# Dense experts of a mixture layer: one wait a unit among the next unit's up products, operands of 128 rows, weights loaded during routing

## The chip, the cores and the metric

The kernel runs on one core of one Trainium2 chip. The metric is the device time of one execution in microseconds (us), the median over several runs. A core has five engines that run side by side and wait for one another through semaphores: PE (TensorE, matrix products; each product first loads a stationary tile of weights into the array, shown as PEld), DVE (VectorE), ACT (ScalarE), POOL (GpSimd) and SP (SyncE, which issues the DMA transfers here). Operands lie in SBUF, with up to 128 rows (partitions); products land in eight banks of PSUM.

## The reference, cut to what matters

Two transformer layers run over 2048 tokens of width 128: window attention and a mixture of experts, then sparse attention with an MLP and a second mixture. The change touches the first mixture alone: 16 experts of hidden width 176 (as 128 + 48 rows), the best two for each token, at most 320 tokens an expert, and a shared expert that every token passes.

```python
logits = x_tokens @ router_w + router_b
vals, idx = jax.lax.top_k(softmax(logits), 2)          # then scaled to sum 1
...
def _mlp(h, wg, wu, wd):
    return jax.nn.silu(h @ wg) * (h @ wu) @ wd
return x + _mlp(x, sw_gate, sw_up, sw_down) + output_tokens
```

## The kernel before

The stages of the program stand one after another, each in a block of its own with a barrier of all engines at its end; each engine's instructions run in the order in which the code writes them. `route_top2` makes the table `weight` (token by expert, zero where an expert is not picked). `experts0` then computes every expert for every token, densely, and scales with that table.

`experts0` works in units. A unit is one expert on one block of 512 tokens; 17 experts (the shared one first, n = 0) times 4 blocks give 68 units, k = 17 b + n. For a unit PE makes three up products in float32 (`up`: L722 the first 128 gate rows, L723 the other 48 gate rows together with the other 48 up rows, L724 the first 128 up rows), and for n > 0 a product in bfloat16 that spreads the block's expert weights over all partitions (`spread_weight`, L734: `sel` and `w_t` have 48 rows, three bfloat16 parts of 16 experts each). ACT takes silu of the gate rows (L785 into s0, 128 rows; L786 into s1, 48 rows). DVE multiplies s1 and s0 with the spread weights (L819, L820), then with the up rows (L824 into h1, 48 rows; L827 into h0, 128 rows) and signals `h_ready`. PE makes the two down products (`down`: L742 from h0, 128 rows; L743 from h1, 48 rows), which add up over the 17 experts of a block in one bank. After a block PE transposes its sum (`turn_out`, L750) and DVE adds it to x (L832). A float32 product is two passes, so the trace shows it as x2.

The loop runs one unit ahead: in iteration k PE makes up(k + 1), then spread(k + 1), then down(k):

```python
for k in range(NB * N):
    if k + 1 < NB * N:
        up(k + 1)
    ...
    if k + 1 < NB * N:
        spread_weight(k + 1)
    down(k)
```

In the iterations with k a multiple of 17 (above 0) it is up(k + 1), turn_out, down(k), spread(k + 1). Ahead of the loop stand up(0), 16 transposes that turn the weight table (L759, in two rounds of 8 with ACT's copies L791 behind each round), and DVE's splitting of that table. SP loads all weights at the head of the stage, three transfers an expert (L709 to L711).

Of the kernel before, what the change touches and what calls it, by code (L numbers as in the profile page):

```python
# [23 lines left out]
P = 128  # L24
D = 128
# [564 lines left out]

def route_top2(nc, c, sem, ap, hn_t, weight, ps):

    EN = E0
    loaded, scored = sem("r_loaded"), sem("r_scored")
    step, shifted, exped, masked, counted = sem("r_step"), sem("r_shift"), sem("r_exp"), sem("r_mask"), sem("r_count")
    with ExitStack() as ctx:
# [38 lines left out]
        def _(dve):  # L635
# [11 lines left out]
            dve.memset(onesb[:], 1.0)  # L647
            dve.wait_ge(loaded, 32)
# [25 lines left out]
def experts0(nc, c, sem, ap, x, hn, hn_t, weight, ps):  # L674
# [5 lines left out]
    loaded = [sem(f"e_loaded{n}") for n in range(N)]  # L680
    step, split, sel_ready = sem("e_step"), sem("e_split"), sem("e_sel")
# [4 lines left out]
    with ExitStack() as ctx:  # L686
        def sb(name, shape, dt=F32):
            return ctx.enter_context(nc.sbuf_tensor(name, shape, dt))

        wgu, wd0, wd1 = sb("e_gu", [P, N, F0W]), sb("e_da", [P, N, D]), sb("e_db", [F0R, N, D])  # L690
        part, rest, parts = sb("e_part", [P, NT, E0], BF16), sb("e_rest", [P, NT, E0]), sb("e_parts", [P, NT, PARTS])
        w_t, sel = sb("e_wt", [PARTS, T], BF16), sb("e_sel", [PARTS, E0, P], BF16)
        pick = sb("e_pick", [PARTS, E0])
# [3 lines left out]
        h1 = [sb(f"e_h1{b}", [F0R, BLK]) for b in range(2)]  # L697
# [4 lines left out]
        def expert(n):  # L702
            return E0 if n == 0 else n - 1

        @block.sync
        def _(sp):
            for n in range(N):
                e = expert(n)
                sp.dma_start(wgu[:, n], ap["w_gu"][e]).then_inc(loaded[n], 16)  # L709
                sp.dma_start(wd0[:, n], ap["w_d0"][e]).then_inc(loaded[n], 16)  # L710
                sp.dma_start(wd1[:, n], ap["w_d1"][e]).then_inc(loaded[n], 16)  # L711

        @block.tensor
        def _(pe):
            def up(k):
                b, n = k // N, k % N
                if b == 0:
                    pe.wait_ge(loaded[n], 48)
                if k >= 2:
                    pe.wait_ge(h_ready, k - 1)  # L720
                o, r = ps[:, 3 * (k % 2):3 * (k % 2) + 3], hn_t[:, b * BLK:(b + 1) * BLK]
                pe.matmul(o[:, 0], wgu[:, n, 0:P], r, start=True, stop=True)  # L722
                pe.matmul(o[0:64 + F0R, 2], wgu[:, n, 2 * P:F0W], r, start=True, stop=True)  # L723
                pe.matmul(o[:, 1], wgu[:, n, P:2 * P], r, start=True, stop=True).then_inc(up_ready, 1)  # L724
# [12 lines left out]
            def down(k):  # L737
                b, n = k // N, k % N
                pe.wait_ge(h_ready, k + 1)
# [12 lines left out]

            up(0)
            pe.wait_ge(split, 1)
            for r in range(2):
                if r:
                    pe.wait_ge(w_taken, 2)
                for i in range(8):
                    last = pe.transpose(ps[0:PARTS, 6 + i // 4, (i % 4) * P:(i % 4 + 1) * P], parts[:, 8 * r + i],  # L759
                                        c["ident"][:])  # L760
                    if i % 4 == 3:
                        last.then_inc(w_turned, 1)
            pe.wait_ge(w_taken, 4)
            pe.wait_ge(sel_ready, 1)
            for k in range(NB * N):
# [12 lines left out]
        @block.scalar  # L778
        def _(act):
            def silu(k):  # L780
                act.wait_ge(up_ready, k + 1)
# [3 lines left out]
                act.activation(s0[k % 2][:], o[:, 0], ACT.Silu)  # L785
# [3 lines left out]
            for q in range(4):  # L789
                act.wait_ge(w_turned, q + 1)  # L790
                act.copy(w_t[:, q * BLK:(q + 1) * BLK], ps[0:PARTS, 6 + q % 2]).then_inc(w_taken, 1)  # L791
# [12 lines left out]
        def _(dve):  # L804
# [7 lines left out]
            def hidden(k):  # L812
                b, n = k // N, k % N
                dve.wait_ge(silu_done, k + 1)
                o = ps[:, 3 * (k % 2):3 * (k % 2) + 3]
                if n:
                    m = E0 * b + n - 1
                    dve.wait_ge(spread, m + 1)
                    dve.tensor_tensor(s1[k % 2][:], spread_bank[0:F0R], s1[k % 2][:], ALU.mult).then_inc(scaled, 1)  # L819
                    dve.tensor_tensor(s0[k % 2][:], spread_bank, s0[k % 2][:], ALU.mult).then_inc(scaled, 1)  # L820
                    dve.wait_ge(scaled, 2 * m + 1)
                if k >= 2:
                    dve.wait_ge(down_ready, k - 1)
                dve.tensor_tensor(h1[k % 2][:], o[64:64 + F0R, 2], s1[k % 2][:], ALU.mult)  # L824
                if n:
                    dve.wait_ge(scaled, 2 * m + 2)
# [16 lines left out]
            then(dve.tensor_tensor(pick[:], c["ident"][0:PARTS, 0:E0], c["ident"][0:PARTS, E0:2 * E0], ALU.add))  # L843
            then(dve.tensor_tensor(pick[:], pick[:], c["ident"][0:PARTS, 2 * E0:PARTS], ALU.add))
            dve.tensor_copy(sel[:], pick[:].unsqueeze(2).to_broadcast([PARTS, E0, P])).then_inc(sel_ready, 1)
# [1301 lines left out]
```

## Time and profile before

| | |
|---|---|
| median of 3 runs | 3924.51 us (3923.89 to 3927.15) |
| profiled execution | 3927.62 us, its span 3925.7 us |
| busy in the span | PE 80%, PE weight loads 33%, DVE 72%, ACT 62%, POOL 30% |
| experts stage | 492.66 us (its first DVE operation) to 858.91 us (its last) |

The span is the time from the first to the last instruction. The busy share of PE counts a product from start to modelled end, and since products are pipelined their modelled ends overlap the next one's start: the distance between the starts of two products tells what one costs. "PEclk" is the granted clock of TensorE, 1.00 for 2.4 GHz and 0.50 for 1.2 GHz. "idle before" a weight load is the time since the end of the load ahead of it.

### The profile page before, as it was taken

How to read it: one execution, taken by the hardware profiler on the slowest of the kernel's cores; microseconds unless marked ns; L12 is line 12 of the kernel's file. 1: busy time of each engine (PE TensorE's matmuls, PEld its weight loads, DVE VectorE, ACT ScalarE, POOL GpSimd, SP SyncE). 2: the span in 40 equal slices, each digit the busy share in tenths (PEclk: the TensorE clock that was granted, in tenths of full speed). 3: DMA queues.
4: the chain of work that ended last, by engine and by line, in shares of the span. 5: the costliest groups of instructions: out<-in, count | busy, mean ns of one | idle time of the engine just before them, and what ended most of it. 6: DMA issues, size and time to landing. Idle time of an engine off the chain costs nothing. (4 is left out here: it accounts for less than half of the span.)

```text
span 3925.7 us, 57639 instructions
## 1 busy us (share of the span) xinstructions
PE 3132.4 (80%) x15490; PEld 1303.0 (33%) x15698; DVE 2820.9 (72%) x6991; ACT 2419.2 (62%) x3511; POOL 1184.8 (30%) x3736
## 2 busy tenths in 40 slices
PE   6899799974777777777777777505999999999879
PEld 3567633322222222222222222101333333333354
DVE  3346554554899999999999999887666666666526
ACT  1256422211999999999999999603555555555420
POOL 0012100003677777777777777400000000000000
PEclk8579899986899999999999999757999999999879
DMA  0000010003520000000000000000000000000000
GB/s 19 0 7 0 1 49 0 1 0 63 75 90 0 1 0 0 0 0 1 0 0 0 0 0 1 1 0 23 19 10 19 19 9 19 9 19 9 12 18 11
DMA packets 24345, 49.69 MB, mean 13 GB/s; under 512 B 6144, under 2 KB 13872, under 8 KB 24080
## 3 DMA queue, kind: packets, MB, share of 16 engines
q1 hardware_dynamic: 24208, 48.24, 5.3%
q14 instruction: 97, 0.79, 0.1%
q8 instruction: 40, 0.66, 0.1%
HBM read 34.20 MB, written 14.02 MB: 12 GB/s over the span
## 5 line engine op out<-in xcount | busy, mean ns | idle before, releaser
L1686 DVE SCALAR_TENSOR_TENSOR b_em<-banks,b_e 128x512 f32<-128x512 f32 x1024 | 651.2, 685 | 333.2 <-ACT b_e L1626 193.9
L1179 DVE MAX8 f_cand<-banks 128x8 f32<-128x256 f32 x2048 | 763.8, 419 | 90.3 <-PE banks L1062 83.5
L1626 ACT ACTIVATE b_e<-banks 128x512 f32<-128x512 f32 x1024 | 536.9, 605 | 452.8 <-PE banks L1540 353.5
L1171 DVE TENSOR_SCALAR_CACHE_REDUCE f_s<-banks 128x2048 f32<-128x2048 f32 x256 | 581.8, 2273 | 37.2 <-PE banks L1062 37.2
L1062 PE MATMUL banks<-f_k,f_q 128*128 (+1 forms) x2003 | 555.5, 422 | 63.4 <-DMA f_k<-parts_k 50.6
L1120 ACT ACTIVATE f_unused<-f_s,nt 128x2048 bf16<-128x2048 f32 x256 | 509.0, 1988 | 54.5 <-DVE f_s L1171 54.4
L1079 PE MATMUL banks<-f_ones,f_reject 128*128 128x512 bf16 x1016 | 375.5, 387 | 207.8 <-DVE f_cand L1179 196.3
L1134 ACT ACTIVATE f_s<-f_s,nt 128x2048 bf16<-128x2048 f32 x256 | 509.1, 1988 | 3.7 <-POOL nt L1317 3.6
L1128 ACT ACTIVATE f_unused<-f_s,f_b1s 128x2048 bf16<-128x2048 f32 x256 | 509.0, 1988 | 3.2 <-POOL f_b1s L1299 3.2
L1563 PE MATMUL banks<-b_e,b_v 128*32 128x512 f32 x2048 | 490.6, 598 | 0.0
L1564 PE MATMUL banks<-b_em,b_v 128*32 128x512 f32 x2048 | 490.6, 598 | 0.0
L1083 PE MATMUL banks<-f_s,f_reject 128*128 128x512 bf16 x996 | 298.3, 424 | 180.2 <-ACT f_s L1134 177.2
L1062 PEld LDWEIGHTS banks<-f_k,f_q 128*128 (+1 forms) x2048 | 221.6, 109 | 379.5 <-issue 192.5
L1524 POOL COPY b_v<-v_all 128x128 f32 (+1 forms) x16 | 4.7, 296 | 1042.7 <-PE banks L1564 873.4
L1540 PE MATMUL banks<-b_q,b_km 128*128 (+1 forms) x900 | 281.3, 383 | 35.6 <-POOL b_v L1524 25.6
L1540 PE MATMUL banks<-b_q,b_kt 128*128 (+1 forms) x1021 | 305.8, 380 | 3.5
L1079 PEld LDWEIGHTS banks<-f_ones,f_reject 128*128 128x128 bf16 x1024 | 98.7, 96 | 495.2 <-DVE f_cand L1179 462.4
L785 ACT ACTIVATE e_s<-banks 128x512 f32<-128x512 f32 x68 | 40.6, 597 | 277.6 <-PE banks L724 277.6
L1083 PEld LDWEIGHTS banks<-f_s,f_reject 128*128 128x128 bf16 x1024 | 84.4, 102 | 315.4 <-ACT f_s L1134 245.8
L1540 PEld LDWEIGHTS banks<-b_q,b_km 128*128 128x128 bf16 x1024 | 78.9, 97 | 312.0 <-issue 187.1
L1563 PEld LDWEIGHTS banks<-b_e,b_v 128*32 128x32 f32 x2048 | 101.8, 109 | 237.0 <-issue 142.2
L576 ACT ACTIVATE w_p<-banks,w_nb,w_all_rq 128x128 f32<-128x128 f32 x256 | 114.9, 454 | 87.3 <-DVE w_nb L539 84.3
(363 smaller groups left out, 4708.7 us busy)
## 6 DMA issues: line engine op xcount, KB each, us to landing
f_q<-parts_q SPq DMA_DIRECT2D x36, 128.0 KB
f_k<-parts_k SPq DMA_DIRECT2D x36, 128.0 KB
stacks_q<-f_q SPq DMA_DIRECT2D x4, 1152.0 KB
stacks_k<-f_k SPq DMA_DIRECT2D x4, 1152.0 KB
b_km<-stacks_k SPq DMA_DIRECT2D x16, 288.0 KB
b_q<-stacks_q SPq DMA_DIRECT2D x16, 288.0 KB
b_kt<-stacks_k SPq DMA_DIRECT2D x16, 288.0 KB
e_gu<-in_w_gu SPq DMA_DIRECT2D x17, 184.0 KB, 2.4
```

What stands on the lines that cost most here:

```text
L1062: return pe.matmul(ps[:, bank + j], qs[:, ds(h, 1), i * P:(i + 1) * P].rearrange("p a q -> p (a q)"), ks[:, ds(h, 1), j * BLK:(j + 1) * BL ...
L1079: pe.matmul(ps[:, NB + j], reject[:], ones[:].to_broadcast([P, BLK]), start=True, stop=False, skip_group_check=True)
L1120: act.activation(unused[0][:], s[i % RING][:], ACT.Sign, bias=nt0[:, ds(t, 1)], accum_out=c0[:, i:i + 1]).then_inc(c0_done, 1)
L1128: act.activation(unused[1][:], s[i % RING][:], ACT.Sign, bias=b1[:, i:i + 1], accum_out=c1[:, i:i + 1]).then_inc(c1_done, 1)
L1134: act.activation(sign[i % RING], s[i % RING][:], ACT.Sign, bias=nt0[:, ds(t, 1)], accum_out=c2[:, ds(t, 1)]).then_inc(c2_done, 1)
L1171: dve.tensor_scalar(s[t % RING][:], ps[:, 0:NB].rearrange("p a k -> p (a k)"), 1.0, None, ALU.mult, ALU.max, accum_out=mx_all[:, t:t + 1]) ...
L1179: dve.max(cand[t % 2][:, 8 * n:8 * n + 8], ps[:, NB + n // 2, (n % 2) * PART:(n % 2 + 1) * PART]).then_inc(near_read, 1)
L1540: pe.matmul(ps[:, bank], keys[:, (j + c) * P:(j + c + 1) * P], r, start=True, stop=True).then_inc(signal, 1)
L1563: pe.matmul(ps[g:g + 32, 6], v9[b][:, n], e[n % KEPT][:], start=at_first, stop=at_last)
L1564: last = pe.matmul(ps[g + 32:g + 64, 6], v9[b][:, n], em[n % KEPT][:], start=at_first, stop=at_last)
L1626: act.activation(e[j % KEPT][:], ps[:, M_BANK[j % BATCH]], ACT.Exp).then_inc(exp_done, 1)
L1686: dve.scalar_tensor_tensor(out=em[j % KEPT][:], in0=ps[:, T_BANK[j % BATCH]], scalar=0.0, in1=e[j % KEPT][:], op0=ALU.is_ge, op1=ALU.mult) ...
```

## The change

Four things change in the first mixture. (1) PE's loop makes the next unit's first two up products, then has one wait (`h_ready`, for the hidden rows of the current unit), then the spread, the third up product and the two down products. (2) The operands with 48 rows (`sel`, `w_t`, `wd1`, `h1`) get 128 rows whose lower 80 are zero. (3) POOL clears these buffers and SP issues the expert weights, in 12 transfers in place of 51, while `route_top2` runs; DVE builds `sel` there too. (4) The 16 transposes of the weight table use four banks and run without a wait among them; each up product signals ACT and DVE by itself, and DVE scales s0 ahead of s1.

```diff
+def expert_buffers(nc, c, sem):
...
+    c["experts0"] = {
+        "hold": hold, "loaded": [sem(f"e_loaded{g}") for g in range(4)], "cleared": sem("e_cleared"),
+        "sel_ready": sem("e_sel"), "gu": sb("e_gu", [P, N, F0W]), "d0": sb("e_da", [P, N, D]), "d1": sb("e_db", [P, N, D]),
+        "w_t": sb("e_wt", [P, T], BF16), "sel": sb("e_sel", [P, E0, P], BF16), "pick": sb("e_pick", [3 * E0, E0]),
+        "h1": [sb(f"e_h1{b}", [P, BLK]) for b in range(2)]}
...
@@ -608,6 +625,20 @@
             sp.dma_start(rb[:], ap["router_b"].to_broadcast([P, EN])).then_inc(loaded, 16)
+            sp.wait_ge(w0["cleared"], 1)
+            for g, (first, last) in enumerate(((E0, E0 + 1), (0, 2), (2, 8), (8, E0))):
+                n = (first + 1) % (E0 + 1)
+                ns = slice(n, n + last - first)
+                for buf, key in ((w0["gu"], "w_gu"), (w0["d0"], "w_d0"), (w0["d1"][0:F0R], "w_d1")):
+                    sp.dma_start(buf[:, ns], ap[key][first:last].rearrange("e p f -> p e f")).then_inc(w0["loaded"][g], 16)
+
+        @block.gpsimd
+        def _(pool):
+            pool.memset(w0["d1"][:].rearrange("p n d -> p (n d)"), 0.0).then_inc(w0["cleared"], 1)
+            pool.memset(w0["sel"][:].rearrange("p e q -> p (e q)").bitcast(F32), 0.0).then_inc(w0["cleared"], 1)
+            pool.memset(w0["w_t"][:].bitcast(F32), 0.0).then_inc(w0["cleared"], 1)
+            pool.memset(w0["h1"][0][:], 0.0).then_inc(w0["cleared"], 1)
+            pool.memset(w0["h1"][1][:], 0.0).then_inc(w0["cleared"], 1)
...
@@ -677,70 +713,61 @@
             def spread_weight(k):
                 b, n = k // N, k % N
                 if n == 0:
                     return
-                if n > 1:
-                    pe.wait_ge(scaled, 2 * (E0 * b + n - 1))
-                elif b:
+                if n == 1 and b:
                     pe.wait_ge(added, b)
-                pe.matmul(spread_bank, sel[:, n - 1], w_t[:, b * BLK:(b + 1) * BLK], start=True, stop=True
+                pe.matmul(spread_bank, sel[0:P, n - 1], w_t[0:P, b * BLK:(b + 1) * BLK], start=True, stop=True
                           ).then_inc(spread, 1)
...
-                pe.matmul(out_bank, wd1[:, n], h1[k % 2][:], start=False, stop=(n == N - 1), skip_group_check=True
+                pe.matmul(out_bank, wd1[0:P, n], h1[k % 2][0:P], start=False, stop=(n == N - 1), skip_group_check=True
                           ).then_inc(down_ready, 1)
...
             for k in range(NB * N):
-                if k + 1 < NB * N:
-                    up(k + 1)
-                if k % N == 0 and k:
-                    turn_out(k // N - 1)
-                    down(k)
+
+                more, turn = k + 1 < NB * N, k % N == 0 and k
+                if more:
+                    up(k + 1, 0)
+                    up(k + 1, 1)
+                if turn:
+                    turn_out(k // N - 1)
+                pe.wait_ge(h_ready, k + 1)
+                if more and not turn:
                     spread_weight(k + 1)
-                else:
-                    if k + 1 < NB * N:
-                        spread_weight(k + 1)
-                    down(k)
+                if more:
+                    up(k + 1, 2)
+                down(k)
+                if turn:
+                    spread_weight(k + 1)
             turn_out(NB - 1)
```

On PE, a regular unit (here in the first block; e_gu are the up weights, e_sel and e_wt the spread's operands, e_da and e_db the down weights; a name in brackets is the semaphore waited for) stood so before:

```order
L722 MATMUL banks<-hn_t,e_gu 128x512 [waits e_h,e_loaded2]
L723 MATMUL banks<-hn_t,e_gu 112x512
L724 MATMUL banks<-hn_t,e_gu 128x512
L734 MATMUL banks<-e_wt,e_sel 128x512 [waits e_scaled]
L742 MATMUL banks<-e_h,e_da 128x512 [waits e_h]
L743 MATMUL banks<-e_h,e_db 128x512
```

And now:

```order
L749 MATMUL banks<-hn_t,e_gu 128x512 [waits e_loaded2]
L751 MATMUL banks<-hn_t,e_gu 112x512
L762 MATMUL banks<-e_wt,e_sel 128x512 [waits e_h]
L753 MATMUL banks<-hn_t,e_gu 128x512
L769 MATMUL banks<-e_h,e_da 128x512
L770 MATMUL banks<-e_h,e_db 128x512
```

The spread has moved ahead of the third up product, and of the three waits on other engines one is left, on the spread.

On PE, where a token block ends, the iteration k = 17 (it makes up(18), turns the first block's sum and makes down(17) of the shared expert) and the start of iteration 18 stood so before:

```order
L722 MATMUL banks<-hn_t,e_gu 128x512 [waits e_h]
L723 MATMUL banks<-hn_t,e_gu 112x512
L724 MATMUL banks<-hn_t,e_gu 128x512
L750 MATMUL banks<-ident,e_out 128x128 [waits e_scaled,e_outtaken]
L750 MATMUL banks<-ident,e_out 128x128 x3
L742 MATMUL banks<-e_h,e_da 128x512 [waits e_outtaken,e_h]
L743 MATMUL banks<-e_h,e_db 128x512
L734 MATMUL banks<-e_wt,e_sel 128x512 [waits e_added]
L722 MATMUL banks<-hn_t,e_gu 128x512 [waits e_h]
L723 MATMUL banks<-hn_t,e_gu 112x512
L724 MATMUL banks<-hn_t,e_gu 128x512
L734 MATMUL banks<-e_wt,e_sel 128x512 [waits e_scaled]
```

And now (turn_out is L777):

```order
L749 MATMUL banks<-hn_t,e_gu 128x512
L751 MATMUL banks<-hn_t,e_gu 112x512
L777 MATMUL banks<-ident,e_out 128x128 [waits e_scaled,e_outtaken]
L777 MATMUL banks<-ident,e_out 128x128 x3
L753 MATMUL banks<-hn_t,e_gu 128x512 [waits e_h]
L769 MATMUL banks<-e_h,e_da 128x512 [waits e_outtaken]
L770 MATMUL banks<-e_h,e_db 128x512
L762 MATMUL banks<-e_wt,e_sel 128x512 [waits e_added]
L749 MATMUL banks<-hn_t,e_gu 128x512
L751 MATMUL banks<-hn_t,e_gu 112x512
L762 MATMUL banks<-e_wt,e_sel 128x512 [waits e_h]
L753 MATMUL banks<-hn_t,e_gu 128x512
```

Behind the first spread of a block two products stand now, where four stood (three up products and the next spread), before PE waits for the hidden rows that this spread feeds.

On SP's queue the routing stage now ends with these rows (r_w and r_b are the router's weights and bias):

```order
L626 DMA r_w<-in_router_w 128x16
L627 DMA r_b<-in_router_b 128x16
L633 DMA e_gu<-in_w_gu 128x368
L633 DMA e_da<-in_w_d 128x128
L633 DMA e_db<-in_w_d 48x128
L633 DMA e_gu<-in_w_gu 128x2x368
...
L633 DMA e_gu<-in_w_gu 128x8x368
L633 DMA e_da<-in_w_d 128x8x128
L633 DMA e_db<-in_w_d 48x8x128
```

The 51 issues of the experts stage are gone, and 12, the last of them eight experts long, stand ahead of the barrier at the routing stage's end.

## Rows read from the trace of the kernel before

**Rows 1.** windows: stretch, length, busy of five engines, PEclk, DMA share, GB/s

```profile
500.00:502.00 2.00, 2.00 (x6) 0.73 (x5) 0.00 (x0) 0.44 (x1) 0.00 (x0) 0.53 0.70 198
...
508.00:590.00 82.00, 82.00 (x175) 27.07 (x174) 42.55 (x64) 17.17 (x32) 0.00 (x0) 1.00 0.09 24
```

**Rows 2.** timeline, PE, one unit: start, us, line, operation, shapes

```profile
562.61 1.12 PE L722 MATMUL banks<-hn_t,e_gu 128*128 128x512 f32 x2
563.57 1.02 PE L723 MATMUL banks<-hn_t,e_gu 128*112 128x512 f32 x2
564.43 1.02 PE L724 MATMUL banks<-hn_t,e_gu 128*128 128x512 f32 x2
565.38 0.39 PE L734 MATMUL banks<-e_wt,e_sel 48*128 48x512 bf16 x1
565.70 1.13 PE L742 MATMUL banks<-e_h,e_da 128*128 128x512 f32 x2
566.75 1.12 PE L743 MATMUL banks<-e_h,e_db 48*128 48x512 f32 x2
567.81 0.70 PE L722 MATMUL banks<-hn_t,e_gu 128*128 128x512 f32 x1
```

**Rows 3.** weight loads, 508 to 862 us: busy, mean ns | idle before

```profile
L724 PEld LDWEIGHTS banks<-hn_t,e_gu 128*128 128x128 f32 x132 | 25.1, 190 | 32.4 <-issue 32.4
...
L743 PEld LDWEIGHTS banks<-e_h,e_db 48*128 48x128 f32 x136 | 20.0, 184 | 51.6 <-issue 51.6
```

**Rows 4.** timeline, PE, across the end of the first token block

```profile
590.43 1.02 PE L724 MATMUL banks<-hn_t,e_gu 128*128 128x512 f32 x2
591.29 1.02 PE L742 MATMUL banks<-e_h,e_da 128*128 128x512 f32 x2
...
593.29 1.12 PE L722 MATMUL banks<-hn_t,e_gu 128*128 128x512 f32 x2
...
595.97 0.60 PE L750 MATMUL banks<-ident,e_out 128*128 128x128 f32 x4
596.41 1.02 PE L742 MATMUL banks<-e_h,e_da 128*128 128x512 f32 x2
597.36 1.12 PE L743 MATMUL banks<-e_h,e_db 48*128 48x512 f32 x2
598.32 0.38 PE L734 MATMUL banks<-e_wt,e_sel 48*128 48x512 bf16 x1
598.63 1.13 PE L722 MATMUL banks<-hn_t,e_gu 128*128 128x512 f32 x2
```

**Rows 5.** timeline, VectorE, the next unit's first and last operation

```profile
598.81 0.68 DVE L819 TENSOR_TENSOR e_s<-banks,e_s 48x512 f32<-48x512 f32 x1 [1.44 <-PE banks L734]
...
600.82 0.69 DVE L827 TENSOR_TENSOR e_h<-banks,e_s 128x512 f32<-128x512 f32 x1
```

**Rows 6.** timeline, PE, a later stage: a bf16 product followed by a float32 one

```profile
3003.13 0.38 PE L1540 MATMUL banks<-b_q,b_kt 128*128 x1
3003.34 0.41 PE L1572 MATMUL banks<-sumsel,b_pvs 128*128 128x18 f32 x3
```

**Rows 7.** timeline, all engines, from the routing stage's start on

```profile
474.79 0.34 SPq L609 DMA_DIRECT2D r_w<-in_router_w  x1
...
492.66 0.29 DVE L835 CAST e_part<-weight 128x256 bf16<-128x256 f32 x1 [0.30 <-PEq L596]
...
496.04 2.08 PE L722 MATMUL banks<-hn_t,e_gu 128*128 128x512 f32 x2 [5.98 <-DMA e_db<-in_w_d]
...
503.64 1.06 PE L759 MATMUL banks<-ident,e_parts 128*48 128x128 f32 x8 [1.01 <-ACT e_wt L791]
```

**Rows 8.** timeline, PE, the stage's last down products

```profile
854.21 1.12 PE L742 MATMUL banks<-e_h,e_da 128*128 128x512 f32 x2 [1.48 <-DVE e_h L827]
```

**Rows 9.** POOL groups: shapes, count | busy, mean ns | idle before

```profile
L1275 POOL MEMSET f_k<- 64x4096 f32 x4 | 13.9, 3507 | 12.2 <-POOLq L866 12.2
```

**Rows 10.** SP queue, issues of one line: ns min/median/max, starts

```profile
L1050 SPq DMA_DIRECT2D f_q<-parts_q x36: 264/1266/3985, 934.2 to 1048.9; - x36
```

More of the change, by code:

```diff
@@ L588, in _, with sb @@
             take_y(NT - 1, 1)
+def expert_buffers(nc, c, sem):
+    N = E0 + 1
+    hold = ExitStack()
+    def sb(name, shape, dt=F32):
+        return hold.enter_context(nc.sbuf_tensor(name, shape, dt))
+    c["experts0"] = {
[3 more added lines that the diff above has]
+        "h1": [sb(f"e_h1{b}", [P, BLK]) for b in range(2)]}
+    return c["experts0"]
 def route_top2(nc, c, sem, ap, hn_t, weight, ps):
     EN = E0
+    w0 = expert_buffers(nc, c, sem)
     loaded, scored = sem("r_loaded"), sem("r_scored")
@@ L647, in _ @@
             dve.memset(onesb[:], 1.0)
+            pick = w0["pick"]
+            then(dve.tensor_tensor(pick[:], c["ident"][0:3 * E0, 0:E0], c["ident"][0:3 * E0, E0:2 * E0], ALU.add))
+            then(dve.tensor_tensor(pick[:], pick[:], c["ident"][0:3 * E0, 2 * E0:3 * E0], ALU.add))
+            dve.wait_ge(w0["cleared"], 2)
+            dve.tensor_copy(w0["sel"][0:3 * E0], pick[:].unsqueeze(2).to_broadcast([3 * E0, E0, P])).then_inc(w0["sel_ready"], 1)
             dve.wait_ge(loaded, 32)
@@ L679, in experts0 @@
     N, PARTS = E0 + 1, 3 * E0
-    loaded = [sem(f"e_loaded{n}") for n in range(N)]
-    step, split, sel_ready = sem("e_step"), sem("e_split"), sem("e_sel")
+    w0 = c["experts0"]
+    loaded, cleared, sel_ready = w0["loaded"], w0["cleared"], w0["sel_ready"]
+    wgu, wd0, wd1, w_t, sel, h1 = (w0[k] for k in ("gu", "d0", "d1", "w_t", "sel", "h1"))
+    step, split = sem("e_step"), sem("e_split")
     w_turned, w_taken = sem("e_wturned"), sem("e_wtaken")
@@ L700, in experts0, with group, up @@
         block = ctx.enter_context(nc.Block())
[L702 to L711, printed above, removed]
+        def group(n):
+            return 0 if n == 0 else 1 if n < 3 else 2 if n < 9 else 3
         @block.tensor
         def _(pe):
-            def up(k):
+            def up(k, part):
                 b, n = k // N, k % N
[L717 to L720, printed above, removed]
+                if b == 0 and part == 0:
+                    pe.wait_ge(loaded[group(n)], 48)
                 o, r = ps[:, 3 * (k % 2):3 * (k % 2) + 3], hn_t[:, b * BLK:(b + 1) * BLK]
-                pe.matmul(o[:, 0], wgu[:, n, 0:P], r, start=True, stop=True)
-                pe.matmul(o[0:64 + F0R, 2], wgu[:, n, 2 * P:F0W], r, start=True, stop=True)
-                pe.matmul(o[:, 1], wgu[:, n, P:2 * P], r, start=True, stop=True).then_inc(up_ready, 1)
+                if part == 0:
+                    op = pe.matmul(o[:, 0], wgu[:, n, 0:P], r, start=True, stop=True)
+                elif part == 1:
+                    op = pe.matmul(o[0:64 + F0R, 2], wgu[:, n, 2 * P:F0W], r, start=True, stop=True)
+                else:
+                    op = pe.matmul(o[:, 1], wgu[:, n, P:2 * P], r, start=True, stop=True)
+                op.then_inc(up_ready, 1)
             def spread_weight(k):
@@ L784, in silu @@
                 o = ps[:, 3 * (k % 2):3 * (k % 2) + 3]
-                act.activation(s0[k % 2][:], o[:, 0], ACT.Silu)
+                act.activation(s0[k % 2][:], o[:, 0], ACT.Silu).then_inc(silu_done, 1)
+                act.wait_ge(up_ready, 3 * k + 2)
                 act.activation(s1[k % 2][:], o[0:F0R, 2], ACT.Silu).then_inc(silu_done, 1)
             silu(0)
-            for q in range(4):
+            act.wait_ge(cleared, 3)
+            for q in range(NB):
                 act.wait_ge(w_turned, q + 1)
-                act.copy(w_t[:, q * BLK:(q + 1) * BLK], ps[0:PARTS, 6 + q % 2]).then_inc(w_taken, 1)
+                act.copy(w_t[0:PARTS, q * BLK:(q + 1) * BLK], ps[0:PARTS, (6, 3, 4, 5)[q]]).then_inc(w_taken, 1)
             for k in range(1, NB * N):
@@ L842, in _ @@
             dve.tensor_copy(parts[:, :, 2 * E0:PARTS], part[:]).then_inc(split, 1)
-            then(dve.tensor_tensor(pick[:], c["ident"][0:PARTS, 0:E0], c["ident"][0:PARTS, E0:2 * E0], ALU.add))
-            then(dve.tensor_tensor(pick[:], pick[:], c["ident"][0:PARTS, 2 * E0:PARTS], ALU.add))
-            dve.tensor_copy(sel[:], pick[:].unsqueeze(2).to_broadcast([PARTS, E0, P])).then_inc(sel_ready, 1)
+            dve.wait_ge(cleared, 5)
             hidden(0)
```

40 lines of the change are left out of this document (18 added, 22 removed).

## The prediction, made before the changed kernel ran

> **What bounds the kernel now.** I read the view by stretches first, to see which engine the experts stage waits for. From 508 to 590 us PE is busy for all 82.00 us, at a granted clock of 1.00 (2.4 GHz), while DVE is busy for 42.55 and ACT for 17.17 [rows 1]. So PE sets the stage's pace, and only what shortens PE's row, or the stage's two ends, can show.
>
> Next the timeline of PE over one unit, for what a product costs between starts [rows 2]. A unit takes 567.81 - 562.61 = 5.20 us. The second up product (L723) takes 0.86. The others take longer: L722 0.96, L724 0.95, L742 1.05, L743 1.06, and the spread L734 0.32. Later in the trace a bfloat16 product of the spread's width is followed after 0.21 by a float32 one [rows 6]. Five times 0.86 and 0.21 make 4.51, so 0.69 of each unit is neither streaming nor a wait for another engine.
>
> The view of the weight loads says where. For L724 the load starts 32.4 / 132 = 0.245 us after the load ahead of it, that is, under the running product. For L743, which has 68 first and 68 second passes, 51.6 us of idle time fall on 68 starts, 0.76 each: the load stands until the product ahead has passed [rows 3]. A unit has four such places: entering L734, L742, L743 and L722. They cost 0.69 / 4 = 0.17 each, about half on the product before and half on the one after.
>
> What do these four share? At all four the stationary operand's height changes: 128, 48, 128, 48, 128 rows. Three also carry a wait, and two a change of precision. The timeline over a block's end separates these [rows 4]. L724 to L742 there has a wait on `h_ready` but no change of height: 591.29 - 590.43 = 0.86, nothing lost. L750 carries two waits and follows L724 at the same height; the four passes to 596.41 take 0.44, the float32 down product after it, which waits as well, starts without a gap. L742 to L743 carries no wait, changes height and loses: L742 takes 597.36 - 596.41 = 0.95, and L743, which starts late in itself, 0.96 and not 1.06, since the spread behind it has 48 rows as well. That step changes precision and waits, and costs nothing. So the change of height alone accounts for the loss; a wait met long before costs nothing, and neither does the step from float32 to bfloat16. The reverse change costs nothing either at 128 rows: 3003.34 - 3003.13 = 0.21 [rows 6].
>
> **The change, part by part.**
>
> *Operands of 128 rows.* The streamed columns stay the same, and a 48-row load takes 184 ns against 190 for one of 128 rows [rows 3], so the padding costs nothing. All heights are then 128, and the four losses go.
>
> A rule speaks against this. If no weight load could run under a product of the same height, all eleven loads of a unit would stand open once the heights agree. Ten float32 loads at 0.190 and one near 0.09 (half of it) would make 4.51 + 1.99 = 6.50 us a unit. The rows of L724, 128 rows after 128 rows, deny it: its loads start under the product before. The Trainium skill says it in "TensorE: Matmul & The Clock Gate", section "The mechanism" (what overlaps and what doesn't): weight loads overlap with products in flight only when the row group differs. This trace disagrees, and shows the opposite: the loads overlap when the height stays.
>
> *One wait a unit.* The waits themselves cost nothing now, so their removal is priced at nothing. The one that is left must be met early, or PE stands. Let S be the start of the spread. DVE starts 598.81 - 598.32 = 0.49 after it and needs 600.82 + 0.69 - 598.81 = 2.70 for its four operations [rows 4, 5]; the hidden rows are ready at S + 3.19. PE meanwhile makes one up, two down and two up products, and pulls the next spread's load ahead by one pass of 0.43: it asks at S + 4.51 - 0.43 = S + 4.08. The wait is met 0.89 us early. Behind it on PE stand the spread, the third up product and both down products, and DVE waits for the first of these; the cycle closes in 3.2 us of 4.51. DVE's changed order (s0 ahead of s1) gives ACT one operation more for the second silu, and the sum of DVE's work is the same. Were the wait met late, each 0.1 us would cost 6.4 us over 64 units.
>
> *Regular units.* 58 of the 67 iterations ahead of the last have the full pattern at PE's pace: 58 x 0.69 = 40.0 us.
>
> *Block ends, three of them.* In the iteration without a spread L722 to L743 go from 4.68 (2.86 from 590.43 to 593.29 and 1.82 as L722 and L723 of [rows 2]) to 5 x 0.86 = 4.30, 0.38 saved. The iteration with turn_out goes from 598.63 - 593.29 = 5.34 to 4.30 + 0.44 + 0.21 = 4.95, 0.39 saved [rows 4]. But the next one now asks for its hidden rows after the spread and two up products, S + 0.21 + 1.72 = S + 1.93, and they come at S + 3.19: PE stands for 1.26, and some 0.1 for a load that couldn't be pulled ahead. This iteration goes from 5.20 to 5.87, 0.67 lost. Together +0.10 a block end, +0.3 in all.
>
> *The head.* The stage starts at 492.66 and its first product at 496.04, held by the weights' arrival [rows 7]. With the weights there, 3.38 us go. The second round of transposes waited 1.01 us for ACT's copies [rows 7]; in four banks it doesn't, and 1.0 goes. PE's clock is at 0.53 from 500 to 502, just above the level of 1.2 GHz, and at 1.00 later [rows 1]; PE had been streaming since 496.04. If it rises at the same time as now, and not 3.4 us sooner, the transposes run at half pace and give back up to 1.7. I take 4.3, bounds 2.6 and 4.4.
>
> *What moves into routing.* POOL clears 5248 columns of 4 bytes. The nearest row, a clearing of 4096 columns on 64 partitions, takes 3507 ns [rows 9]: 4.5 us, under a routing stage that lasts 492.66 - 474.79 = 17.9 us [rows 7] and leaves POOL idle. DVE's three operations for `sel` stand where DVE waits for the router's scores. SP issues 12 transfers once the first buffer is cleared, behind the router's own. That is 1.9 us in (2176 of the 4096 columns of [rows 9]), at 476.7. They carry 17 x 272 KB = 4.7 MB (128x368, 128x128 and 48x128 elements of 4 bytes an expert). At the 198 GB/s that the DMA engines moved at 0.70 busy [rows 1] they take 24 us, to 500.7, at full occupancy 17. The shared expert's weights go first and are long there at 492.66; the last group, of eight, is first read nine units in, some 35 us after 500.7. What could cost is SP itself: its issues take 0.26 us when the queue is free and up to 3.985 when it is full [rows 10], and SP must have issued all before the barrier lets the next stage begin. I take 0; the bound above is the transfers' own end at the slower rate, 500.7 - 492.66 = 8 us.
>
> *The tail.* For the last unit PE stood 1.48 us for the hidden rows [rows 8]. Now it has the third up product and two down products behind the last spread: S + 0.21 + 2.58 = S + 2.79 against S + 3.19, so 0.4 is left: 1.1 saved, and 0.2 in the last down products: 1.3.
>
> **Sum.** 40.0 + 0.3 + 4.3 + 1.3 = 45.9 us. The profiled execution took 3927.62 us, 3.1 above the median of 3924.51; it should come to 3881.7, and the median to **3878.6**.
>
> **The rivals.**
> - *SP is held at the barrier.* For it: the full queue of [rows 10], and transfers of up to 1024 runs. Against it: 16 us of lead. Price 2 to 8 us: 3881 to 3887.
> - *The one wait still breaks PE's row*, at 0.17 in each of 64 units: 11 us, 3890. For it: where height and wait come together they can't be told apart. Against it: L742 and L750 in [rows 4].
> - *The change of precision breaks it too*, twice a unit: 22 us, 3901. Against it [rows 4, 6].
> - *The four losses stay*, since they belong to the switch between tiles of another kind, not to height. Then head and tail are left (4.3 + 1.1) and three stalls of 1.36 are new: about 1 us, 3923, no change.
> - *Slower: the clock.* PE's row has no gaps left. The stage's loop would take 307 us (58 x 4.51 and 45 for the block ends) at 2.4 GHz; where the clock is granted at the half level a stretch takes double. From 15% of the loop on, 46 us, the gain is spent; at a third of it the kernel takes 3980. Against it: at 1.00 PE was busy for the whole of [rows 1].
> - *Slower: loads don't overlap at equal height* (the rule above): 64 x 1.30 = 83 us lost, head and tail kept: 4003. The trace all but excludes it.
>
> **How the numbers follow.** The forecast has 0.70, within 3874 to 3884; SP's hold 0.12, the wait 0.07, the precision 0.03, no change 0.03, the clock 0.03, open loads 0.02. A measurement of this kernel tells 0.2%, 8 us, from no change. Faster: 0.92; same 0.03; slower 0.05. The range runs from 3872 (a head and stalls at their best bounds) to 3893 (past the wait's case).
>
> **What would show it.** In the changed kernel's trace: a unit of 4.5 us between starts of L749; loads of L762, L769, L770 and L749 some 0.24 us after the load ahead; DVE's first scaling 0.5 us after L762; three stalls of about 1.3 us on L762 after a block's end; the first L749 within 0.3 us of the stage's start. It is wrong if units stay near 5.2, if loads of 0.76 us idle remain at L762 or L753, if the routing stage grows, or if the granted clock leaves 1.00 in the loop.

## The result, and the profile after

| | before | changed |
|---|---|---|
| median of 4 executions | 3924.43 us (3923.89 to 3927.15) | 3861.78 us (3859.37 to 3878.28) |
| profiled execution | 3927.62 us | 3878.28 us, its span 3876.6 us |
| experts stage: start of its first DVE operation to start of its last | 492.66 to 858.22: 365.6 us | 492.71 to 811.63: 318.9 us |

The changed kernel is faster: recorded ratio 0.9863, 95% interval 0.9839 to 0.9887 (the quotient of the two medians above is 0.9840). The forecast was 3878.6 in a range of 3872 to 3893, so the median lies 10 us below the range. The profiled execution, though, lost 3927.62 - 3878.28 = 49.3 us, and 46.6 of these in the experts stage, where 45.9 were forecast. That the stage came out as computed and the median did not is what the experiments had to explain.

The view by stretches, which answers to the second row of [rows 1]:

```profile
508.00:590.00 82.00, 80.84 (x200) 35.32 (x199) 47.23 (x71) 21.54 (x37) 0.00 (x0) 1.00 0.00 0
```

PE still sets the pace; the 1.16 us that it lacks of 82.00 are one stall at a block's end. No transfer runs there any more, and the granted clock is at 1.00. It holds 200 passes in place of 175 (a float32 product is two).

PE's rows for one unit, from the timeline, with the loads under them [rows 2]:

```profile
559.73 1.02 PE L749 MATMUL banks<-hn_t,e_gu 128*128 128x512 f32 x2
...
560.59 1.02 PE L751 MATMUL banks<-hn_t,e_gu 128*112 128x512 f32 x2
...
561.02 0.10 PEld L762 LDWEIGHTS banks<-e_wt,e_sel 128*128 128x128 bf16 x1 [0.25 <-issue]
561.45 0.38 PE L762 MATMUL banks<-e_wt,e_sel 128*128 128x512 bf16 x1
...
561.66 1.02 PE L753 MATMUL banks<-hn_t,e_gu 128*128 128x512 f32 x2
561.93 0.69 DVE L851 TENSOR_TENSOR e_s<-banks,e_s 128x512 f32<-128x512 f32 x1 [1.80 <-PE banks L762]
...
562.52 1.02 PE L769 MATMUL banks<-e_h,e_da 128*128 128x512 f32 x2
...
563.38 1.02 PE L770 MATMUL banks<-e_h,e_db 128*128 128x512 f32 x2
563.38 0.19 PEld L770 LDWEIGHTS banks<-e_h,e_db 128*128 128x128 f32 x1 [0.24 <-issue]
...
564.24 1.02 PE L749 MATMUL banks<-hn_t,e_gu 128*128 128x512 f32 x2
```

The unit takes 564.24 - 559.73 = 4.51 us, five steps of 0.86 and one of 0.21, where it took 5.20. The spread's load starts 0.25 us after the load ahead of it. VectorE's first scaling starts 0.48 after the spread, 0.49 in the sum. Over the whole stage, the view of the weight loads has these groups (line, shape, count | busy, mean ns | idle before them), to compare with [rows 3]:

```profile
L770 PEld LDWEIGHTS banks<-e_h,e_db 128*128 128x128 f32 x136 | 25.8, 190 | 32.5 <-issue 32.5
...
L749 PEld LDWEIGHTS banks<-hn_t,e_gu 128*128 128x128 f32 x134 | 25.4, 190 | 32.4 <-issue 32.3
```

The second down product's loads have 32.5 / 136 = 0.24 us ahead of each, where 0.76 stood ahead of 68.

PE behind the end of the first token block, which answers to [rows 4]:

```profile
582.28 0.38 PE L762 MATMUL banks<-e_wt,e_sel 128*128 128x512 bf16 x1
...
582.49 1.02 PE L749 MATMUL banks<-hn_t,e_gu 128*128 128x512 f32 x2
...
583.35 1.02 PE L751 MATMUL banks<-hn_t,e_gu 128*112 128x512 f32 x2
...
585.53 0.39 PE L762 MATMUL banks<-e_wt,e_sel 128*128 128x512 bf16 x1 [1.16 <-DVE e_h L861]
```

Two float32 products from 582.49 would end their streaming at 584.21. The next spread starts at 585.53, 1.32 later: the new stall, as forecast (1.26 and 0.1).

The head [rows 7] and the tail [rows 8], from the timeline:

```profile
492.71 2.05 PE L749 MATMUL banks<-hn_t,e_gu 128*128 128x512 f32 x2 [2.60 <-PEq L613]
...
497.97 2.18 PE L784 MATMUL banks<-ident,e_parts 128*48 128x128 f32 x16
...
501.06 1.10 PE L749 MATMUL banks<-hn_t,e_gu 128*128 128x512 f32 x2 [0.91 <-issue]
...
808.27 1.13 PE L769 MATMUL banks<-e_h,e_da 128*128 128x512 f32 x2 [0.30 <-DVE e_h L861]
```

The first product starts with the stage, the 16 transposes run in one piece, and the loop's first product comes at 501.06 where it came at 505.41: 4.35 us earlier, against 4.3 in the sum. At the tail 0.30 us of waiting are left of 1.48.

What moved into routing, from the timelines of SP and DVE:

```profile
483.48 4.16 SPq L633 DMA_DIRECT2D e_da<-in_w_d  x1
487.69 2.11 SPq L633 DMA_DIRECT2D e_db<-in_w_d  x1
...
477.81 1.85 DVE L683 CAST e_sel<-e_pick 48x2048 bf16<-48x2048 f32 x1 [2.43 <-POOL e_sel L638]
```

The routing stage takes as long as it did (17.8 us; 17.9 before). But SP's last issue ends at 489.80, 2.9 us before the stage does: the rival in which SP is held at the barrier was near.

### The profile page after: what moved, and what is told of

It reads as the page before. It is cut to its first block and busy times, and to the rows that moved or that the text cites. A ratio compares the mean times of both kernels' runs of the same rounds, so it can differ in the third digit from the quotient of the medians.

```text
span 3876.6 us, 57798 instructions
## 1 busy us (share of the span) xinstructions
PE 3109.4 (80%) x15698; PEld 1316.1 (34%) x15698; DVE 2820.5 (73%) x6991; ACT 2426.5 (63%) x3511; POOL 1181.5 (30%) x3741
## 5 line engine op out<-in xcount | busy, mean ns | idle before, releaser
L1572 PE MATMUL banks<-b_q,b_km 128*128 (+1 forms) x1024 | 308.6, 383 | 25.9 <-POOL b_v L1556 25.6
```

What stands on the lines that cost most here:

```text
L1572: pe.matmul(ps[:, bank], keys[:, (j + c) * P:(j + c + 1) * P], r, start=True, stop=True).then_inc(signal, 1)
```

## The experiments

Three ideas are weighed. Theory 1, that of the prediction: the height of the stationary operand breaks PE's row, and the waits cost nothing. Its rival: the order and the waits make the gain. And, once the executions were seen to fall into two groups, theory 3: a stage ahead of the change decides the group, by whether TensorE's clock rises early in it. "Stage" below is the experts stage, from the start of its first DVE operation to the start of its last.

### The changed kernel once more

No edit.

> The changed kernel once more, as the yardstick of this group. What is open is the 16 us by which its median lies below its own profiled execution. If they belong to this program (something after the experts stage runs faster when no trace is taken), the median comes out at 3859 to 3864 us again. If they were chance of that one measurement, it comes out near 3878 us, the profiled execution's time.

Measured: 3861.29 us (3856.08 to 3873.13, 4 executions), ratio 0.9863 (0.9837 to 0.9889); stage 317.5. But the kernel before, timed 17 times around these runs, had a median of 3911.64, where the four executions of the first measurement had 3924.43. Its times fall into two groups: 10 from 3905.54 to 3913.59, and 7 from 3922.98 to 3929.44. The changed kernel's fall apart in the same way: 3878.28 and 3873.13 on one side, six from 3856.08 to 3863.76 on the other. So the median came out where the first reading has it, but not for the reason given there: the kernel before has the two groups as well. The recorded ratios and their intervals, here and below, know nothing of groups.

### Padding alone

The kernel before, with its loop, its three waits and its 51 transfers; only the operands are padded and cleared:

```diff
-                pe.matmul(spread_bank, sel[:, n - 1], w_t[:, b * BLK:(b + 1) * BLK], start=True, stop=True
+                pe.matmul(spread_bank, sel[0:P, n - 1], w_t[0:P, b * BLK:(b + 1) * BLK], start=True, stop=True
...
-                pe.matmul(out_bank, wd1[:, n], h1[k % 2][:], start=False, stop=(n == N - 1), skip_group_check=True
+                pe.matmul(out_bank, wd1[0:P, n], h1[k % 2][0:P], start=False, stop=(n == N - 1), skip_group_check=True
```

> The kernel before with 128-row operands alone: order, waits and transfers stay as they were (the buffers are cleared in the routing stage). Theory 1, a change of the stationary operand's height makes PE load in the open: units of 4.51 us, no stall after a block's end, experts stage 40 to 45 us shorter than before. Rival, the waits on PE make the load stand open: three of the four waits of a unit are still there, so units of about 5.0 us and 10 us at most. For the 16 us outside the stage: none of the transfers is changed, so if they come from the fewer and earlier transfers, the median lies 38 to 45 us below before and no further.

Measured: 3881.44 us (3869.12 to 3883.54), ratio 0.9912 (0.9890 to 0.9934); stage 320.8, which is 44.8 less than before. (The median is only 30.2 below that of before, since five of its six executions lie in the upper group, 3878.40 to 3883.54.) One unit in its timeline:

```profile
566.07 1.02 PE L750 MATMUL banks<-hn_t,e_gu 128*128 128x512 f32 x2
...
568.64 0.38 PE L762 MATMUL banks<-e_wt,e_sel 128*128 128x512 bf16 x1
568.64 0.41 PEld L770 LDWEIGHTS banks<-e_h,e_da 128*128 128x128 f32 x2 [0.33 <-issue]
568.86 1.02 PE L770 MATMUL banks<-e_h,e_da 128*128 128x512 f32 x2
...
570.58 0.59 PE L750 MATMUL banks<-hn_t,e_gu 128*128 128x512 f32 x1
```

570.58 - 566.07 = 4.51 us, with the old order and all three waits. So the height alone makes the unit's gain. Nor are 48 rows as such at fault: at a block's end of before, the spread's load stands behind a product of 48 rows too, and is early:

```profile
597.89 0.09 PEld L734 LDWEIGHTS banks<-e_wt,e_sel 48*128 48x128 bf16 x1 [0.24 <-issue]
```

What the new order and the early weights add to the padding is 320.8 - 318.9 = 1.9 us. From the stage's start to the loop's first product it is 8.35 us in place of 11.50 with padding alone; at the tail PE waits 0.30 in place of 1.97. Against these 4.8 stand 2.9 us at the three block ends, where the stall of 1.32 replaces a loss of 0.35.

### The changed kernel with operands of 48 rows

The opposite: order, early weights and single wait of the changed kernel; the spread and the second down product read 48 rows again:

```diff
-                pe.matmul(spread_bank, sel[0:P, n - 1], w_t[0:P, b * BLK:(b + 1) * BLK], start=True, stop=True
+                pe.matmul(spread_bank, sel[0:PARTS, n - 1], w_t[0:PARTS, b * BLK:(b + 1) * BLK], start=True, stop=True
...
-                pe.matmul(out_bank, wd1[0:P, n], h1[k % 2][0:P], start=False, stop=(n == N - 1), skip_group_check=True
+                pe.matmul(out_bank, wd1[0:F0R, n], h1[k % 2][0:F0R], start=False, stop=(n == N - 1), skip_group_check=True
```

> The changed kernel with the spread and the second down product on 48 rows again (the zero rows are left unread); one wait a unit, early transfers and transposes stay. Theory 1 (height): four changes of height a unit are back, units of about 5.2 us, and only head and tail are left, some 5 us less the stalls after a block's end, so the stage is 2 to 6 us shorter than before. Rival (waits): units near 4.5 us and the stage 40 us shorter. For the 16 us outside: if they come from the transfers, the median lies 16 us further below before than the stage alone makes it.

Measured: 3909.84 us (3904.28 to 3920.11, 12 executions), ratio 0.9991 (0.9975 to 1.0007): no difference. Stage 361.9, that is 3.6 less than before. The loads at both heights, from the view of the weight loads:

```profile
L770 PEld LDWEIGHTS banks<-e_h,e_db 48*128 48x128 f32 x132 | 19.4, 184 | 50.0 <-issue 50.0
...
L749 PEld LDWEIGHTS banks<-hn_t,e_gu 128*128 128x128 f32 x128 | 19.0, 188 | 48.2 <-issue 48.2
```

50.0 us of idle time on 66 first loads are 0.76 each, and L749, which follows a product of 48 rows here, has the same. With four changes of height a unit nearly all of the gain is gone, whatever the order.

### Two changes of height in place of four

The changed kernel, with the second down product alone on 48 rows (the second edit of the one above).

> The changed kernel with the second down product alone on 48 rows (its zero rows are left unread), the spread on 128. Theory 1 (each change of the stationary operand's height costs 0.17 us): two changes a unit, so units of 4.51 + 0.35 = 4.86 us and a stage of about 341 us. Rival (one change of height is enough to lose the pull-ahead for the whole unit): units of about 5.2 us.

Measured: 3893.55 us (3886.92 to 3909.12, 6 executions), ratio 0.9948 (0.9926 to 0.9971); stage 344.9, 26.0 more than the changed kernel's. PE's timeline:

```profile
561.53 1.12 PE L749 MATMUL banks<-hn_t,e_gu 128*128 128x512 f32 x2
562.49 1.02 PE L751 MATMUL banks<-hn_t,e_gu 128*112 128x512 f32 x2
563.57 1.02 PE L753 MATMUL banks<-hn_t,e_gu 128*128 128x512 f32 x2
564.43 1.02 PE L769 MATMUL banks<-e_h,e_da 128*128 128x512 f32 x2
565.38 1.12 PE L770 MATMUL banks<-e_h,e_db 48*128 48x512 f32 x2
566.43 1.12 PE L749 MATMUL banks<-hn_t,e_gu 128*128 128x512 f32 x2
```

(The spread's own record between 562.49 and 563.57 is missing.) The unit takes 4.90: L769 0.95, L770 1.05, L749 0.96, the others as in the changed kernel. Two changes of height cost 4.90 - 4.51 = 0.39, some 0.2 each, where four cost 0.69, 0.17 each. The rows of before say why these two cost more than half: of the 0.69, the two changes around its second down product take 0.39 as well (0.09 on the product ahead, 0.20 on itself, 0.10 on the one behind), and the two around the short spread 0.30 (0.09, 0.11, 0.10).

### No stall at a block's end

The first spread of a block moves between the two down products, and in the iteration behind it the third up product goes ahead of the wait:

```diff
+                if between is not None:
+                    spread_weight(between)
...
+                late = k % N == 1 and k > 1
+                if late:
+                    up(k + 1, 2)
                 pe.wait_ge(h_ready, k + 1)
...
-                if more:
+                if more and not late:
                     up(k + 1, 2)
-                down(k)
-                if turn:
-                    spread_weight(k + 1)
+                down(k, k + 1 if turn else None)
```

> The changed kernel with two edits at a block's end: the first spread of a block stands between the two down products ahead of it, and in the iteration after it the third up product stands ahead of the wait. The three stalls of about 1.3 us on the spread should go, so the stage is 3.5 to 4.2 us shorter than in the changed kernel; were they hidden behind something else, no change.

PE's timeline at the first block's end:

```profile
566.46 0.38 PE L762 MATMUL banks<-e_wt,e_sel 128*128 128x512 bf16 x1
566.68 1.02 PE L772 MATMUL banks<-e_h,e_db 128*128 128x512 f32 x2
567.53 1.02 PE L749 MATMUL banks<-hn_t,e_gu 128*128 128x512 f32 x2
568.39 1.02 PE L751 MATMUL banks<-hn_t,e_gu 128*112 128x512 f32 x2
569.25 1.02 PE L753 MATMUL banks<-hn_t,e_gu 128*128 128x512 f32 x2
570.11 0.38 PE L762 MATMUL banks<-e_wt,e_sel 128*128 128x512 bf16 x1
```

Between the two spreads stand four float32 products, 3.65 us, and none of them waits. The stage takes 314.9, 4.0 less than the changed kernel's 318.9: three stalls of 1.3. Yet the median over six executions is 3869.35 (3859.13 to 3877.97; ratio 0.9888, 0.9866 to 0.9911), 8 us above the changed kernel beside it. The trace says better by 4.0, the medians worse by 8. Its times lie on both sides too.

### Where the two groups come from

I compared the profiled executions stage by stage. Outside the experts they agree within 3 us in each stage, but for two. The second layer's search for its sparse attention, with its loads (from POOL's first operation on `i_kp` to the start of the last MAX8), takes anything from 1613 to 1624 us, without groups; nearly all of that spread lies ahead of the first MAX8 (89.4 to 98.9 us), for from the first to the last it is 1523.4 to 1525.5. And the projection of queries, keys and values, from 30 to 204 us and far ahead of the change, measured from its first transfer to the first POOL operation of the stage behind it, has two lengths: 173.5 us in the profiled executions of before, of the changed kernel and of its repetition, 173.1 with padding alone, but 159.0 with 48 rows, 159.6 without the stall, 159.9 with two changes of height. The two are 14 us apart, as the groups of total times are. Its first products, in the timeline of before:

```profile
35.26 3.78 PE L233 MATMUL banks<-hn_t,p_wq 128*128 128x512 f32 x4 [6.02 <-DMA p_kw<-in_k_norm]
...
40.40 2.05 PE L233 MATMUL banks<-hn_t,p_wq 128*128 128x512 f32 x2
...
43.81 2.06 PE L233 MATMUL banks<-hn_t,p_wq 128*128 128x512 f32 x2
```

and in that of the changed kernel with 48 rows:

```profile
35.28 3.70 PE L233 MATMUL banks<-hn_t,p_wq 128*128 128x512 f32 x4 [6.04 <-DMA p_kw<-in_k_norm]
...
39.63 1.10 PE L233 MATMUL banks<-hn_t,p_wq 128*128 128x512 f32 x2
...
41.38 1.10 PE L233 MATMUL banks<-hn_t,p_wq 128*128 128x512 f32 x2
```

A chunk (one float32 product and eight narrow ones) takes 43.81 - 40.40 = 3.41 us in the one and 41.38 - 39.63 = 1.75 in the other, a factor of two, which is that between 1.2 and 2.4 GHz. In before this lasts until about 66 us. TensorE stood for 6.0 us ahead of the stage's first products in both, waiting for their weights, and both began at the half pace: the first four passes take 3.78 and 3.70 us, where they take 1.88 at the full one (with six added products, below). So the pace at the start does not tell the kinds apart, but whether it rises a few us later.

The difference is that of the stage's first block of 512 tokens alone. The other three blocks run at the half pace in all thirteen traces, those of the short kind too. With 48 rows:

```profile
73.36 2.05 PE L233 MATMUL banks<-hn_t,p_wq 128*128 x2
...
76.77 2.06 PE L233 MATMUL banks<-hn_t,p_wq 128*128 x2
```

That is 3.41 us a chunk again, and each of these blocks begins behind pauses of PE (in before of 2.65 and 2.16 us). If each lost what the first one loses in the long kind, 14 us, some 40 us would lie there; this is an estimate, and no run tried it.

**Warm start.** Theory 3's test: products that nobody reads fill that wait. Three float32 products of 512 columns go ahead of the stage's own, in before, in the changed kernel and in the version without the stalls:

```diff
+            for i in range(3):
+                pe.matmul(ps[:, 7], c["ident"][:], hn_t[:, i * BLK:(i + 1) * BLK], start=True, stop=True)
             pe.wait_ge(loaded, 16 * 6)
```

> The kernel before with three float32 products added that nobody reads, 512 columns each, on PE at the head of the projection stage (30 to 35 us), where PE waits for that stage's weights. Theory 3: single executions lie 15 us apart because TensorE's clock rises some 4 us into that stage in some of them (stage 159.0 us, as in the profiles of the two kernels named changed_with_48_rows and no_stall_at_block_end) and stays at the half level for the stage's first block in the others (173.5 us, as in the four other profiles). If PE is at work 5 us earlier, the clock should be up at or near the first real product in every execution: projection stage near 157 to 159 us, all runs of this kernel within some 8 us and near 3909 us, with none near 3925. Rival: the 15 us come from something else and the added products only shift it; the runs still fall into two groups, near 3909 and near 3924 us.

> The changed kernel with the same three added products. Theory 3: all runs in one group near 3860 us, none near 3876, and 47 to 50 us below the kernel before with the same products; so the change is worth what it shows in the experts stage (46.6 us) and some 2 us behind it. Rival (the change itself makes some executions 15 us faster): the distance between the two kernels with added products is 60 us or more.

> The changed kernel with no stalls at a block's end and the same three added products. Experts stage near 315 us, 3.9 below the changed kernel's; if the clock is what spread the earlier runs, the median lies near 3856 us, 3 to 5 us below the changed kernel with the added products.

Measured: before 3910.02 (12 executions, ten of them from 3906.49 to 3912.93, two at 3921.99 and 3923.08); changed 3860.05 (3858.32 to 3860.87, 4); without the stalls 3857.30 (3850.42 to 3860.06, 5), 2.8 below the changed kernel where 3 to 5 were expected. The kernel before without the added products lay in the upper group 10 times of 19 in the same measurement. So the products helped, but two executions deny "always". One of these two is the profiled one; its PE:

```profile
30.34 2.81 PE L226 MATMUL banks<-hn_t,ident 128*128 128x512 f32 x6 [0.93 <-PEq L139]
35.58 3.20 PE L235 MATMUL banks<-hn_t,p_wq 128*128 128x512 f32 x4 [2.43 <-DMA p_kw<-in_k_norm]
```

The products ran at full pace, ended at 33.15, and TensorE stood for 2.43 us again. The stretches (columns as in [rows 1]):

```profile
34.00:36.00 2.00, 0.42 (x1) 0.30 (x2) 0.16 (x1) 0.00 (x0) 0.00 (x0) 1.00 0.08 9
...
38.00:54.00 16.00, 16.00 (x50) 11.40 (x50) 4.03 (x6) 2.98 (x5) 0.00 (x0) 0.50 0.00 0
```

After that pause the granted clock fell to the half level, and stayed there with PE busy for the whole of 38 to 54 us. Its projection stage took 172.7; it took 158.5 in the changed kernel, whose added products took 4.34 us and left 0.72 of waiting.

**Longer warm start.** If the pause matters, six products, which reach to the weights' arrival even at full pace, must do what three did in most executions:

```diff
+            for i in range(6):
+                pe.matmul(ps[:, 7], c["ident"][:], hn_t[:, i % 4 * BLK:(i % 4 + 1) * BLK], start=True, stop=True)
```

> The kernel before with six products that nobody reads, in place of three, ahead of the projection stage's own, so that TensorE doesn't stand until its weights come (about 35.4 us). Theory 3 (the stage's length hangs on the clock that TensorE has when its own products begin): all executions are near 3910, none near 3922; the profiled one has a projection stage of about 159 us and passes 0.43 us apart at 36 to 40 us. Rival (what the stage does is set by something other than TensorE's work ahead of it): again some executions near 3922, at a rate like that of the kernel before without them.

> The changed kernel with the six products. Theory 3: all executions at 3856 to 3865, projection stage 159 us; the difference to the kernel before with the six products, like for like, is 46 to 50 us. Rival: some executions near 3873.

> The version without the stalls at a token block's end, with the six products. Theory 3: all executions at 3850 to 3861, 3 to 4 us below the changed kernel with the six products. Rival: some executions near 3870.

| with six added products | median | executions | projection stage, profiled | experts stage, profiled |
|---|---|---|---|---|
| before | 3907.61 | 12: 3905.18 to 3913.86 | 157.8 | 367.6 |
| changed | 3862.37 | 4: 3860.53 to 3864.41 | 159.4 | 317.6 |
| without the stalls | 3854.71 | 5: 3852.93 to 3859.26 | 159.9 | 313.5 |

None of the 21 lies in an upper group, while 9 of the 17 executions of the kernel before beside them do (3921.29 to 3927.61). PE in the timeline of before with six products:

```profile
30.12 5.39 PE L226 MATMUL banks<-hn_t,ident 128*128 128x512 f32 x12 [0.93 <-PEq L139]
35.34 1.88 PE L235 MATMUL banks<-hn_t,p_wq 128*128 128x512 f32 x4
...
38.03 1.10 PE L235 MATMUL banks<-hn_t,p_wq 128*128 128x512 f32 x2
```

No pause ahead of 35.34, and full pace from the first product on. With the groups gone, the change is worth 3907.61 - 3862.37 = 45.2 us (a difference of two medians of one measurement, 1.2%); 46 to 50 were expected. The version without the stalls, with six products, is the fastest: recorded ratio to the kernel before 0.9835 (0.9813 to 0.9857), in which the end of the long kind counts too; against before with six products it is 52.9 us lower. It is 7.7 us below the changed kernel with six products, where 3 to 4 were expected. The profiled executions are 8.4 apart: 4.1 in the stage and 3.5 in the search, whose length varies anyway.

## Why the prediction was wrong where it was

The mechanism and the sum held, step by step:

- **The change of height costs, waits and precision do not.** Padding alone, with three waits and both changes of precision, brings the unit to 4.51; 48 rows alone take nearly all of it back. The rivals with the wait and with the precision fall, and so does the one in which the losses stay.
- **Loads at equal height.** The rival by the rule falls: with all heights at 128 rows the loads start some 0.24 us after the load ahead (the third up product's 0.33, behind the spread's single pass), and what stands open are the loads at a change of height, 0.76. The Trainium skill's sentence that weight loads overlap with products in flight only when the row group differs ("TensorE: Matmul & The Clock Gate", section "The mechanism") says the opposite of these runs.
- **Regular units** 0.69 each, as forecast. **Stalls at block ends** 1.32, forecast 1.36. **The head** 4.35, forecast 4.3 (the granted clock was 0.50 from 492.7 to 497.0 us and 0.81 from there to 501.0, when the transposes ran). **The tail's** wait fell by 1.18, forecast 1.1, and what stands behind it by 0.65 (from 4.01 to 3.36), forecast 0.2. In all 46.6, forecast 45.9. **The move into routing** cost nothing, with 2.9 us to spare where the prediction reckoned with 16; POOL's clearing took 5.7 us (474.90 to 480.60), 4.5 in the sum.

The step that failed is the last one: "The profiled execution took 3927.62 us, 3.1 above the median of 3924.51; it should come to 3881.7, and the median to 3878.6." It takes the rest of the program to last as long in every execution. The profiled one came to 3878.28, within 3.4 us, and that is luck in part: it was of the same long kind as the profiled execution of before. But the projection stage has two lengths, some 14 us apart, and all three executions of before that I had (3923.89 to 3927.15, within 0.1%) were of the long kind, while three of the changed kernel's four were of the short one. That these three were short is read from their totals, since only profiled executions have a trace; the thirteen traces bear it out, five with 172.7 to 173.5 us and eight with 157.4 to 159.9: wherever a kernel's totals fall into two groups, its profiled execution with the long stage is in the upper one, that with the short stage in the lower one. Of 57 executions of the kernel before, 30 took 3920.52 to 3929.44 and 27 took 3905.25 to 3917.90. Medians of like kinds differ by 3910.95 - 3859.63 = 51.3 (short) and by 48.9 (long; 3924.6 and the mean of 3878.28 and 3873.13); with the six products by 45.2. The first measurement's 62.7 is the change plus a change of kind.

The same step set the range. It was made of the costs in doubt inside the stage alone, and for "A measurement of this kernel tells 0.2%, 8 us, from no change" the prediction names no source; the three runs at hand agreed within 0.1% by chance. Nothing in the one trace of before gives the short kind away; but the half pace at 40 us behind a wait of 6.0 us was there to be read, and a range that allowed for it, from 3858 (14 us below its 3872) on, would have had the median.

What separates these 45 to 51 us from the stage's own 46.5 to 50.0 lies in stages that the change does not touch, above all in the search: it took 4.1 us less in the profiled execution of the changed kernel than in that of before, and 3.7 more in the pair with six products. Why it varies is not settled.

## What to carry to other kernels

Where float32 products of some 512 columns follow one another on TensorE, look in the timeline for a load that starts 0.76 us after the one ahead in place of 0.24: if the stationary operands differ in height, pad them with zero rows, and leave waits that are met early alone. Before a difference of a few tenths of a per cent is read from medians, lay the profiled executions of both kernels side by side, stage by stage, the untouched ones too; a stage that begins behind an idle TensorE can take one of two lengths. Its first block can be steadied by unread products that reach to its first operands, and then medians tell apart what 14 us of chance had hidden.

## What was not expected of the hardware

- **A pause can cost far more than itself.** A wait of 6.0 us, or 2.43 in one execution, was followed by the half pace up to about 66 us, 14 us in total, though PE was busy for 16.00 of 16.00 us from 38 to 54. In the traces with the short stage the pace is full from 40.2 us on or earlier, though without added products the same wait stands ahead. Behind the pauses at the starts of the three later blocks the pace is half in every trace (in before the granted clock is 0.50 from 118 to 140 us, with PE busy throughout). The Trainium skill ("TensorE: Matmul & The Clock Gate", section "What's actually happening") says that the number of products at the low clock differs between runs of one kernel, and that this costs under 1% of a typical span; 14 of 3925 us are 0.4%, which agrees with that share; with the estimated 40 us of the later blocks it would be 1.4%. Why the pace stayed low through work without a gap, no run here shows.
- **The clock's column can read wrong.** In the trace of before it reads 1.00 from 38 to 54 us while a chunk takes 3.41 us; in before with three products a chunk of the same length stands beside 0.50. The distance between equal products is the safer reading.
- **Issues of large transfers.** SP's last three issues took 1.40 (the up weights of eight experts), 4.16 and 2.11 us behind nine shorter ones of 0.33 to 1.08.
- **VectorE's copy of `e_sel`** took 1.85 us while POOL was clearing buffers, and 1.22 in before and with padding alone, where POOL was idle.
